# Perceiver layer on one core: the second pair's context load, the small parameters and the idle products at the start

### Which function is being tuned?

```python
def xattn(latents, context):           # latents 32 x 64 x 128, context 32 x 128 x 128
    lat = layernorm(latents, ln_l_w, ln_l_b)
    ctx = layernorm(context, ln_c_w, ln_c_b)
    q = (lat @ Wq) as 16 heads of 64;  k, v = split(ctx @ Wkv), as 16 heads of 64
    attn = softmax(clip(q @ k.T * 64 ** -0.5, -11, 11))
    return (attn @ v) joined @ Wo + bo

x = x + xattn(_layernorm(x), ctx_1024)
x = x + linear_attention(_layernorm(x))    # phi(h @ wq), phi(h @ wk), h @ wv, causal sums, wo, then a small FFN
x = x + experts(_layernorm(x))             # argmax of a gate over 8, w1[e], relu, w2[e]
```

### Which lines change?

On SyncE the load of the second pair's context, with its wait, moves from behind all weights to ahead of Wo and what follows it; the second clearing of the slots stands directly behind the first, and the loop begins at pair 2. On TensorE the turning of the small parameters moves behind the turning and absorbing of Wq and Wk, their copy on VectorE moves behind the splitting of `absorbed`, and the idle products are ten. The counts of the waits follow.

```diff
--- before.py
+++ after.py
@@ -363,6 +363,9 @@
             for half in range(2):
                 part = slice(half * DH, (half + 1) * DH)
                 sp.dma_start(proj_diag[part, part], wts["proj"]).then_inc(proj_loaded, 16)
+
+            sp.wait_ge(z_in_ready, 1)
+            sp.dma_start(ctx_in[:], ctx_v[1]).then_inc(ctx_loaded, 16)
             sp.dma_start(wo_x[:], wts["Wo"].rearrange("(c p) n -> p c n", p=P)).then_inc(weights_loaded, 16)
             sp.dma_start(wv_raw["l"][:], wts["wv"]).then_inc(wv_loaded["l"], 16)
             sp.dma_start(state[:, 2:, :], x_v[2:NG].rearrange("g p d -> p g d")).then_inc(x_loaded, 16)
@@ -377,7 +380,8 @@
 
             sp.wait_ge(empty_ready, 3)
             empty_slots(0)
-            with sp.Fori(1, NG) as g:
+            empty_slots(1)
+            with sp.Fori(2, NG) as g:
                 sp.wait_ge(z_in_ready, g)
                 sp.dma_start(ctx_in[:], ctx_v[g]).then_inc(ctx_loaded, 16)
                 empty_slots(g)
@@ -458,22 +462,21 @@
                 last.then_inc(bank_filled[bank], 1)
 
             pe.wait_ge(consts_ready, 2)
-            for _ in range(20):
+            for _ in range(10):
                 mm(ps[7][:, 0:P], ident[:], ident[:], start=True, stop=True)
-            pe.wait_ge(small_loaded, 16 * NSMALL)
-            nc.tensor.transpose(ps[7][:, 0:rows_in.shape[0]], rows_in[:], ident[0:rows_in.shape[0], 0:rows_in.shape[0]])\
-                .then_inc(bank_filled[7], 1)
             pe.wait_ge(raw_x_loaded, 16 * 2)
-            pe.wait_ge(bank_drained[7], 1)
             for name in ("Wq", "Wk"):
                 for half in range(2):
                     turn_weights(name, half)
             for bank in (0, 1, 2, 7):
-                pe.wait_ge(bank_drained[bank], 2 if bank == 7 else 1)
+                pe.wait_ge(bank_drained[bank], 1)
             for group in range(2):
                 absorb(group)
+            pe.wait_ge(small_loaded, 16 * NSMALL)
             for bank in (0, 1, 2, 7):
-                pe.wait_ge(bank_drained[bank], 3 if bank == 7 else 2)
+                pe.wait_ge(bank_drained[bank], 2)
+            nc.tensor.transpose(ps[7][:, 0:rows_in.shape[0]], rows_in[:], ident[0:rows_in.shape[0], 0:rows_in.shape[0]])\
+                .then_inc(bank_filled[7], 1)
 
             def waits_alone():
 
@@ -857,7 +860,7 @@
             weights_turned("Wk", 0, 1)
             for group in range(2):
                 for par in range(2):
-                    absorbed_high(group, par, 3 if (group, par) == (1, 1) else 2)
+                    absorbed_high(group, par, 2)
             act.wait_ge(rows_ready, 1)
 
             def filled(stage, name, g):
@@ -1380,16 +1383,16 @@
                 on(xb, x_normalise)
 
             in_stats(Pair(0, 0))
-            dve.wait_ge(bank_filled[7], 1)
-            V.tensor_copy(rows_t[:], ps[7][:, 0:rows_in.shape[0]]).then_inc(bank_drained[7], 1)
-            dve.wait_ge(bank_drained[7], 1)
-            dve.sem_inc(rows_ready, 1)
             in_normalise(Pair(0, 0))
             weights_turned("Wq", 1, 1)
-            weights_turned("Wk", 1, 2)
+            weights_turned("Wk", 1, 1)
             for group in range(2):
                 for par in range(2):
                     absorbed_low(group, par, 2 * group + par + 1)
+            dve.wait_ge(bank_filled[7], 3)
+            V.tensor_copy(rows_t[:], ps[7][:, 0:rows_in.shape[0]]).then_inc(bank_drained[7], 1)
+            dve.wait_ge(bank_drained[7], 3)
+            dve.sem_inc(rows_ready, 1)
             dve.wait_ge(consts_ready, 2)
             steps(dve, even, odd)
```

### Where does the old version spend its time?

One profiled execution on the slowest core, in us unless ns is written; L12 is line 12 of the kernel. 1 busy time (PEld: TensorE's weight loads), 2 busy tenths in 40 slices (PEclk: granted clock), 3 DMA queues, 4 the chain that ended last, 5 costly groups with the idle time before them and its releaser, 6 DMA issues.

```text
span 579.4 us, 17345 instructions
## 1 busy us (share of the span) xinstructions
PE 522.8 (90%) x6140; PEld 462.4 (80%) x6140; DVE 393.9 (68%) x1319; ACT 345.5 (60%) x644; POOL 130.6 (23%) x210
## 2 busy tenths in 40 slices
PE   6578999999999999999999999999995677787995
PEld 5475778888898989898988989898974566687995
DVE  2256666867887697678778876976677256453673
ACT  1336558548775965796487759756951654313652
POOL 4100302211212121212112121212002142221454
PEclk9779999999999999999999999999998789997998
DMA  8902202202201120202022011200015014103330
GB/s 240 313 23 84 83 1 83 85 1 85 83 3 42 44 83 0 82 8 74 0 82 82 0 40 42 83 2 2 1 39 146 28 39 164 38 29 79 102 94 15
DMA packets 37486, 36.54 MB, mean 63 GB/s; under 512 B 2514, under 2 KB 33545, under 8 KB 37432
## 3 DMA queue, kind: packets, MB, share of 16 engines
q1 hardware_dynamic: 35712, 32.49, 18.9%
q0 software_dynamic: 1632, 3.30, 2.0%
q10 hardware_dynamic: 88, 0.03, 0.0%
HBM read 15.81 MB, written 20.46 MB: 63 GB/s over the span
## 4 chain that ended last, share of the span: by engine, by line
PE 78%; DVE 6%; issue 5%; SPq 4%; ACT 3%; DMA 2%; POOL 2%; POOLq 0%; DVEq 0%
PE bank L511 14%; PE bank L513 11%; PE bank L512 11%; PE bank L580 9%; PE bank L562 7%; PE bank L571 5%; PE bank L796 4%; PE bank L634 3%; PE bank L803 3%; PE bank L618 3%; PE bank L645 2%; PE bank L652 2%; PE bank L505 2%; DMA ctx_in<-in_ctx_dram 2%; SPq L369 1%
## 5 line engine op out<-in xcount | busy, mean ns | idle before, releaser
L886 ACT ACTIVATE t_hi<-bank 128x512 fp32r<-128x512 f32 x64 | 37.7, 598 | 57.6 <-PE bank L513 56.3
L1149 DVE SCALAR_TENSOR_TENSOR qk_t<-bank,l_parts 128x512 f32<-128x512 f32 x64 | 43.6, 687 | 32.0 <-ACT l_parts L921 31.5
L1142 DVE TENSOR_TENSOR t_lo<-bank,t_hi 128x512 fp32r<-128x512 f32 x64 | 43.0, 688 | 20.1 <-ACT t_hi L886 19.2
L917 ACT ACTIVATE l_parts<-bank 128x512 f32<-128x512 f32 x64 | 38.1, 596 | 28.3 <-PE bank L513 26.8
L1158 DVE TENSOR_SCALAR clipped<-bank 128x512 f32<-128x512 f32 x64 | 43.8, 684 | 16.1 <-PE bank L513 15.4
L875 ACT ACTIVATE x_parts<-bank 128x512 f32<-128x512 f32 x64 | 37.2, 593 | 25.3 <-PE bank L513 25.3
L511 PE MATMUL bank<-lat_hi,absorbed_lo 128*128 128x256 f32 x128 | 40.8, 318 | 8.3 <-DVE t_lo L1142 6.0
L511 PE MATMUL bank<-h_hi,qk_phi_lo 128*128 128x256 f32 x128 | 39.1, 306 | 8.1 <-POOL h_lo L1512 7.8
L562 PE MATMUL bank<-x_parts 128*64 128x65 f32 x1024 | 43.9, 227 | 2.6 <-DVE o_x L1176 2.5
L1487 POOL TENSOR_TENSOR rstd_r<-var_r,minus_half 128x1 f32<-128x1 f32 x16 | 8.9, 559 | 165.3 <-DVE var_r L1067 165.3
L562 PEld LDWEIGHTS bank<-x_parts 128*64 128x64 f32 x1024 | 35.0, 137 | 11.8 <-DVE o_x L1176 3.7
(11 more groups left out here) (216 smaller groups left out, 1492.9 us busy)
## 6 DMA issues: line engine op xcount, KB each, us to landing
slots_dram<-empty_record SPq DMA_DIRECT2D x16, 1028.0 KB, 5.9
ctx_in<-in_ctx_dram SPq DMA_DIRECT2D x16, 128.0 KB, 2.2
qk_t<-in_L_ffn_w_dram SPq DMA_DIRECT2D x1, 2048.0 KB, 8.2
l_parts<-slots_dram SPq DMA_DIRECT2D x23, 64.5 KB
o_l<-slots_dram SPq DMA_DIRECT2D x23, 64.0 KB, 1.9
records<-in_x_dram SPq DMA_DIRECT2D x1, 896.0 KB, 9.6
qk_t<-in_L_xattn_Wq_dram SPq DMA_DIRECT2D x1, 512.0 KB, 7.0
qk_t<-in_L_xattn_Wkv_dram SPq DMA_DIRECT2D x1, 512.0 KB, 8.7
```

The source lines that it names most:

```text
L917: nc.scalar.activation(neg_relu[:, k % 2, :], bank[:], ACT.Relu, scale=-1.0).then_inc(relu_ready, 1)
L1142: V.tensor_tensor(t_lo[:, 2 * k:2 * k + 2, :], bank[:].rearrange("p (m t) -> p m t", m=2), t_hi[:, 2 * k:2 * k + 2, :].bitcast(F32), ALU.s ...
L1149: V.scalar_tensor_tensor(out=qk_t[:, 2 * k:2 * k + 2, :].rearrange("p a b -> p (a b)"), in0=bank[:], scalar=0.0, in1=phi_exp[:, k % 2, :], ...
```

### How fast was the old version?

| | before |
|---|---|
| median of three runs | 581.31 us (579.17 to 582.33) |
| profiled execution, its own time | 581.15 us |
| span of the profile | 579.4 us |
| mean granted clock of TensorE | 0.964 |
| PE busy | 522.8 us (90%) |
| DVE busy | 393.9 us (68%) |
| ACT busy | 345.5 us (60%) |
| POOL busy | 130.6 us (23%) |

### What was expected?

It took TensorE as the bound (PE busy 90% of the span), but not in the first 45 us. Terms -5.2 - 1 + 1 were summed to about -5.3 us, giving 575.8 us, between 572.8 and 578.8.

### What happened to the run time?

Change in run time: -0.75%.

The changed kernel takes 576.5 us (median of 20 executions, 573.54 to 582.25) against 580.77 us for the kernel before (median of 20, 579.17 to 585.95). The ratio of times is 0.9925, with a 95% interval of 0.9905 to 0.9946: 4.3 us in the medians, or 0.75%, faster. The profiled execution of the changed kernel took 577.17 us, with a span of 575.3 us.

What follows compares the result with a forecast made beforehand.

Steps and rivals of the forecast that it cites:

- main mechanism: First 45 us: issuing the second pair's context near 11.5 us ends VectorE's 9.18 us idleness and TensorE's 5.25 us wait.
- two terms of the front: Before the first t product: turning starts 0.6 us earlier; possible half clock in turning and absorbing costs 1.5 to 2.
- The wait vanishes: 5.2 us.: At the first t_lo: it follows t_hi at about 24.7, TensorE goes straight on from the local turning at 26.6; 5.2 us.
- The load has about 9 us of queue before it, lands near 17 to 20, and the held-up weights are wanted only later.: Second pair's context, issued near 11.5 us: lands before VectorE wants it at 20.9; held-up weights are wanted after 50 us.
- The clock comes back sooner: about 1 us.: Behind the local turning: without the gap TensorE's clock is up soon after 26 us, gaining about 1 us.
- The turning starts 0.6 us earlier, but ten idle products may let the clock fall, which costs 1.5 to 2, and the front loses about 1.: Front: no wait for small parameters gains 0.6 us; their later return costs 0.2; half clock may cost 1.5 to 2.
- The rest of the kernel as before.: Everything behind the first 45 us: no change in time, so the sum of about -5.3 us reaches the end.

### Why was the prediction right, and what it left out?

The forecast was 575.8 us, between 572.8 and 578.8, and the measured median is 576.5. Its main mechanism is shown; the loss in the last quarter of the span was put at nothing, two terms of the front were too small and cancelled, and the close hit is in part luck, as is said below.

**The main cause.** The second pair's context, issued at 21.17 us behind the weights and a clearing of the slots, landed near 30 us, and VectorE, whose order puts this pair's statistics ahead of the first t_lo (the low part of t, the product of the turned latents with the absorbed weights), stood idle for 9.18 us; TensorE waited 5.25 us for that t_lo. With the load moved ahead VectorE had the context when it came to it at 21.86, and TensorE's wait was gone: this is the main cause of the 4.3 us by which the median fell. It is shown from three sides. With the load moved alone the kernel took 575.17 us against 582.05 (ratio 0.9889, 0.9834 to 0.9944), with the third pair's context 7.9 us earlier. With the load put back into the changed kernel the gain was gone (580.91 us, ratio 0.9986, 0.9951 to 1.002). With the load left late and only VectorE's statistics moved behind the sixth t_lo, the third pair's context came 6.5 us earlier and the ratio was 0.9894 (0.9837 to 0.9951). So what cost was neither the transfer nor the queue as such, but a wait for it that stood ahead of work that did not need it. The Trainium skill, "DMA: Bandwidth & Descriptors", section "Queues, rings and completion order", says that each DMA engine takes a queue's descriptors in the order of its ring. The traces agree: behind the weights the 128 KB of this context landed 8.8 us after issue, and a load of this size takes 2.3 us in the median of the changed kernel's profile.

**"The wait vanishes: 5.2 us."** Right. From the first t product to TensorE's going on behind the local turning it was 9.41 us before (22.45 to 31.86) and 4.26 after (23.45 to 27.71), which is 5.15 less.

**"The load has about 9 us of queue before it, lands near 17 to 20, and the held-up weights are wanted only later."** The wait of 9 us was too long, and the error did no harm. By the profile's record of the transfer the load landed 5.0 us after its issue at 10.47, near 15.5 us, which is 6 us before VectorE came to it; with the load moved alone it took 2.5 us. The forecast counted the queue as it was before. But SyncE, which now waits for the first pair to be normalised before it issues this load, issues nothing else meanwhile: Wo went out at 10.90 in place of 8.13. That less was queued for this reason is argued; with the load alone, where SyncE waited until 13.10, the DMA engines' busy share fell to 0.60 from 12 to 14 us, against 1.09 before. The held-up weights did no harm: between 11 and 60 us the changed kernel waits for no transfer but that of Wk ahead of the turning, and before the change Wo was first read at 60.8 us.

**"The clock comes back sooner: about 1 us."** Right in kind, and the forecast was somewhat small. TensorE went on at 27.71 and ran with no gap, the granted clock was 0.83 over the window from 27 to 32 us and 1.00 from 32 to 35, where before it was 0.50 from 32 to 35. The lead grew from 4.15 us at the going on to 5.56 at the third pair's context, 1.4 us. With the load moved alone the clock was up earlier still and the lead was 7.9 us, of which 0.5 came from an earlier start of the t products. The Trainium skill, "TensorE: Matmul & The Clock Gate", section "HAM oscillation — how this bites in real kernels", describes a kernel whose TensorE waits for a transfer at every step of its loop and starts again at the lower clock behind each wait. The trace agrees, though here TensorE waited for VectorE, and VectorE for the transfer: the clock was 0.50 from 32 to 36 us, behind the 5.25 us wait, and 1.00 in the same 4 us of the changed kernel.

**"The turning starts 0.6 us earlier, but ten idle products may let the clock fall, which costs 1.5 to 2, and the front loses about 1."** Right in its sum for the first profile, with both terms too small, and not a fixed cost. There the ten products of the identity with itself, which nothing reads, ended at 9.0 us, TensorE was idle for 1.91 us, the turning (transposing) of Wq and Wk took 3.04 us in place of 1.94 and absorbing 3.77 in place of 2.06, and the first t product was 1.0 us late. The turning began 1.25 us earlier than before (10.91 against 12.16), twice what was forecast. From there to the first t product it took 12.5 us with the fall of the clock, and 10.05 in another execution of the same kernel without it, so the fall cost 2.5 us and not 2 at most. In that other execution the first t product came at 20.80, 1.65 us ahead of before. Over four profiles with ten products the clock fell twice. In the four with twenty it held through the absorbing, and the changed kernel with twenty had its first t product at 21.91. So ten products win 1.1 us over twenty when the clock holds (20.80 against 21.91) and lose 1.5 to 1.8 when it falls (23.45 and 23.74). Which is better on average these runs don't settle: the kernel with twenty took 574.33 us (ratio to before 0.985, 0.9799 to 0.99), against 0.9905 to 0.9946 for ten on another chip, and the tail alone scatters by 4.6 us (below).

**"The rest of the kernel as before."** This is the step that failed, though the time stayed in the range. The gain of the first 45 us was forecast as 5.3 us and came to 5.56, but the whole gain is 4.1 us between the profiles and 4.3 between the medians. (The forecast's own terms, 5.2 and 1 less 1, add up to 5.2, and 581.31 less 5.3 is 576.0 and not 575.8; neither matters here.) In the profile of the changed kernel 1.5 us are lost between 428 and 477 us. The busy times by window and the products behind an idle time of 1.51 us, of before and then of after, show the same work 5.4 to 5.5 us apart:

```profile
433.00:436.00 3.00, 1.42 (x14) 0.87 (x10) 2.57 (x10) 1.08 (x2) 0.00 (x0) 1.00 0.27 72
436.00:439.00 3.00, 2.92 (x23) 2.79 (x24) 1.96 (x9) 0.60 (x1) 0.92 (x2) 1.00 1.05 310
...
436.08 0.50 PE L511 MATMUL bank<-wv_hi,h_lo 128*128 128x512 f32 x1 [1.51 <-DVE l_parts L1163]
...
436.88 1.95 PE L580 MATMUL bank<-wo_x,ot_x 128*128 128x128 f32 x16
```

```profile
427.54:430.54 3.00, 1.42 (x15) 0.88 (x10) 2.56 (x10) 1.09 (x2) 0.00 (x0) 1.00 0.34 60
430.54:433.54 3.00, 2.90 (x14) 2.77 (x15) 1.85 (x8) 0.60 (x1) 0.92 (x2) 0.65 1.03 307
...
430.64 0.50 PE L514 MATMUL bank<-wv_hi,h_lo 128*128 128x512 f32 x1 [1.51 <-DVE l_parts L1166]
...
431.44 2.94 PE L583 MATMUL bank<-wo_x,ot_x 128*128 128x128 f32 x13
```

TensorE was busy for 1.42 us of three in both, with the same idle time of 1.51 us at the end, and then the clock fell in the changed kernel and held in the kernel before: the products behind it took 2.94 us in place of 1.95. What decides this is in no row. The same idle time stands in all eight profiles that were taken of six kernels (the two kernels, the experiments, and the changed kernel three times), and the clock fell behind it in four: in two of three of the changed kernel, with twenty idle products in it, and in the kernel before with only VectorE's statistics moved. The stretch from the load of the experts' second weights to the end of the span, the tail, took 146.05 to 150.66 us over these profiles, and 147.0 to 150.7 in three executions of the changed kernel alone. The tail's clock therefore differs between executions of one kernel, and the kernel before is no exception: 13 executions of it on a second chip had spans of 576.2 us at a mean granted clock of 0.974 up to 583.9 us at 0.950. Whether the change makes a long tail more likely stays open: with the context's load late and VectorE's order as before there are two profiles, with tails of 146.05 and 146.18, and the gain in the medians (4.3 us) is 1.3 us short of the gain in the front (5.56).

**Luck in the hit.** The profiled execution's 5.56 us in the first 45 us is one draw: in the other two executions of the changed kernel the third pair's context was issued at 45.46 and 42.08 us, which is 5.1 and 8.5 us ahead of before. A larger lead in some executions and a longer tail in others met near the forecast.

### What carries over to other kernels?

An engine works in the order of its program, so a wait for a transfer belongs behind all the work that does not need it; here moving the load ahead and moving the waiting instructions back each gave 1.1% by themselves. Before a front is made faster, look which wait ends last behind it: with that wait in place a front of 1.5 us less was worth nothing. Idle products that are to keep the clock up should reach to the real work: with twenty the clock held in four profiles of four, and with ten in two of four. A load with a wait of its own also holds up everything behind it on the same queue, here by 2.8 us (Wo at 10.90 in place of 8.13), which cost nothing here: those weights were wanted much later.

### What did the runs show of the hardware that was not expected?

Stretches of idleness that differ little had opposite outcomes: in front of the turning 1.91 and 2.06 us were followed by half clock and 1.70 and 1.38 were not, and one and the same idle time of 1.51 us at about 430 us was followed by a fall in four profiles of eight (to a mean of 0.65 over the next 3 us in the changed kernel) and by 1.00 in the other four, the kernel before among them. With such falls the time of one execution moves by several microseconds: the changed kernel had spans of 572.0, 575.3 and 578.8 us, and of the 6.8 us between the shortest and the longest 3.4 come from the first 45 us and 3.6 from the tail. A change of 4 us is thus not to be read from one profile's span, but it can be read from times inside the spans: the third pair's context came at 42.08 to 45.46 us with the change and at 50.58 and 50.52 with its load late.
